# Four-layer graph network on one Trainium2 core: the exponentials' transposes move behind the second product of the second projection

## The diff under test

The transposes of the exponentials leave their place between projections 0 and 1. `split_product` gets a hook, `between`, that it calls ahead of its third product (index 2); projection 1 of the second-layer visits passes the transposes through it. Two of projection 1's nine products now stand ahead of the wait for the exponentials, and seven behind the transposes. The number of products and transposes, their operands and their banks stay as they were. The last phase has L = 1, so no visit there has l = 1.

```diff
-def split_product(pe, out, his, los, rhis, rlos, first=True, close=True, late=None, late_lo=None):
+def split_product(pe, out, his, los, rhis, rlos, first=True, close=True, late=None, late_lo=None, between=None):
...
     for i, (a, b) in enumerate(products):
         if late and i == early:
             pe.wait_ge(*late)
+        if between and i == 2:
+            between()
         last = pe.matmul(out, a, b, start=(first and i == 0), stop=(close and i == len(products) - 1))
     return last
...
-            def project(j, it, l, p, v):
+            def project(j, it, l, p, v, between=None):
...
-                    [w_hi[:, w, c] for c in range(KC)], [w_lo[:, w, c] for c in range(KC)]).then_inc(pj_ready, 1)
+                    [w_hi[:, w, c] for c in range(KC)], [w_lo[:, w, c] for c in range(KC)],
+                    between=between).then_inc(pj_ready, 1)
...
-                if l:
-                    transpose_exps(it, l, p, v)
-                project(1, it, l, p, v)
+                project(1, it, l, p, v, between=(lambda: transpose_exps(it, l, p, v)) if l else None)
```

## What the kernel has to compute

```python
def layer(h, params):
    wl, b_l, ws, b_s, wr, b_r, g, beta = params
    u = jnp.einsum('bid,bjd->bij', h, h) / temper
    a = jax.nn.softmax(u, axis=-1)
    delta = a * adjacency_matrix
    attn = delta / (jnp.sum(delta, axis=-1, keepdims=True) + 1e-10)
    hl = h @ wl.T + b_l
    hs = h @ ws.T + b_s
    hr = h @ wr.T + b_r
    diag_a = jnp.diagonal(attn, axis1=1, axis2=2)
    ctx = jnp.einsum('bij,bjd->bid', attn * upper, hl) + diag_a[..., None] * hs + jnp.einsum('bij,bjd->bid', attn * lower, hr)
    mean = ctx.mean(-1, keepdims=True)
    var = ctx.var(-1, keepdims=True)
    o = (ctx - mean) / jnp.sqrt(var + LN_EPS) * g + beta
    return (jax.nn.relu(o), None)
```

## The kernel as it stood

| | |
|---|---|
| time, median of three runs | 2942.09 us (2941.46 to 2942.94) |
| profiled execution | 2938.71 us, span 2937.0 us |
| TensorE busy in the span | 2855.7 us (97%) |
| VectorE / ScalarE / GpSimd busy | 82% / 66% / 50% |
| TensorE busy from 1400 to 1500 us, inside the second phase | 99.14 of 100 us |
| granted TensorE clock from 1400 to 1500 us | 1.00 |
| products of the projections, mean of one (`w_hi`,`h_lo`) | 337 ns |

### Its profile

One profiled execution on the slowest core, in us unless ns is written; L12 is line 12 of the kernel. 1 busy time (PEld: TensorE's weight loads), 2 busy tenths in 40 slices (PEclk: granted clock), 3 DMA queues, 4 the chain that ended last, 5 costly groups with the idle time before them and its releaser, 6 DMA issues. The chain is left out here.

```text
span 2937.0 us, 67539 instructions
## 1 busy us (share of the span) xinstructions
PE 2855.7 (97%) x21632; PEld 2754.0 (94%) x21632; DVE 2404.7 (82%) x5899; ACT 1924.0 (66%) x4968; POOL 1470.8 (50%) x1446
## 2 busy tenths in 40 slices
PE   8999999999998999999999997999999998999997
PEld 7999999999998999999999997898898997999997
DVE  5887887887887887888788788788888886899998
ACT  4444444444445667667667665888888887777776
POOL 1323323323323554554554553556656555777776
PEclk9999999999999999999999998999999999999998
DMA  5111011011012011011011011111111111222221
GB/s 174 37 43 43 29 43 43 29 43 43 29 44 70 28 38 36 25 39 36 25 39 36 25 38 31 58 50 43 44 50 38 50 50 38 66 62 70 67 62 58
DMA packets 124413, 137.39 MB, mean 47 GB/s; under 512 B 8128, under 2 KB 124352, under 8 KB 124352
## 3 DMA queue, kind: packets, MB, share of 16 engines
q1 hardware_dynamic: 124352, 136.62, 15.2%
HBM read 82.06 MB, written 54.53 MB: 47 GB/s over the span
## 5 line engine op out<-in xcount | busy, mean ns | idle before, releaser
L294 PE MATMUL g_pj<-w_hi,g_h_hi 128*128 128x384 f32 x2112 | 730.0, 346 | 5.2 <-DVE g_h_lo L1249 3.1
L294 PE MATMUL g_pj<-w_hi,g_h_lo 128*128 128x384 f32 x2112 | 712.3, 337 | 0.0
L294 PE MATMUL g_pj<-w_lo,g_h_hi 128*128 128x384 f32 x2112 | 483.5, 337 | 0.0
L294 PEld LDWEIGHTS g_pj<-w_hi,g_h_hi 128*128 128x128 f32 x2112 | 399.0, 189 | 9.2 <-DVE g_h_lo L1249 3.4
L294 PEld LDWEIGHTS g_pj<-w_hi,g_h_lo 128*128 128x128 f32 x2112 | 399.4, 189 | 0.0
L294 PEld LDWEIGHTS g_pj<-w_lo,g_h_hi 128*128 128x128 f32 x2112 | 378.5, 188 | 0.0
L1043 POOL TENSOR_TENSOR g_own<-g_vself,g_bself 128x384 f32<-128x384 f32 x192 | 192.9, 1013 | 217.8 <-ACT g_bself L1121 156.9
L1735 ACT ACTIVATE mh_e_s<-mh_a_s,mh_nb 128x128 f32<-128x128 f32 x768 | 297.0, 394 | 1.6 <-DVE mh_nb L1829 1.6
L294 PE MATMUL g_pj<-g_h_hi,w_hi 128*128 128x256 f32 x1152 | 289.3, 281 | 1.8 <-ACT g_h_hi L528 1.8
L294 PE MATMUL g_pj<-g_h_hi,w_lo 128*128 128x256 f32 x1152 | 288.9, 280 | 0.0
L1115 ACT ACTIVATE g_v_hi<-g_pj 128x384 fp32r<-128x384 f32 x384 | 184.3, 484 | 110.9 <-PE g_pj L294 109.7
(11 more groups left out here) (207 smaller groups left out, 8185.2 us busy)
## 6 DMA issues: line engine op xcount, KB each, us to landing
x<-o SPq DMA_DIRECT2D x96, 384.0 KB, 2.8
xin<-x SPq DMA_DIRECT2D x96, 384.0 KB, 3.6
xin<-in_x SPq DMA_DIRECT2D x32, 384.0 KB, 3.6
out_x<-o SPq DMA_DIRECT2D x32, 384.0 KB, 2.8
adjin<-in_adj SPq DMA_DIRECT2D x64, 128.0 KB, 3.3
adjin<-adj_t SPq DMA_DIRECT2D x64, 128.0 KB, 3.3
adj_t<-g_adj_t SPq DMA_DIRECT2D x32, 128.0 KB, 2.9
raw<-in_L_gnn_W_left SPq DMA_DIRECT2D x3, 576.0 KB, 4.7
```

What stands on the lines that cost most here:

```text
L294: last = pe.matmul(out, a, b, start=(first and i == 0), stop=(close and i == len(products) - 1))
```

## Forecast, written ahead of the run

TensorE was taken to bound the second phase; gains of about 0.25 us (k = 2) and 0.35 us (k = 3) over 16 iterations give 9.6 us, so 2942.1 - 9.6 = 2932.5 us, range 2929 to 2939.

## On the chip

New time over old: 0.9967, so close to no change.

The changed kernel takes 2932.52 us in the median against 2941.46 us for the kernel before in the same series, 8.9 us less: ratio 0.9967, interval [0.9958, 0.9977]. The profiled span fell from 2937.0 to 2928.6 us with the same 67539 instructions. In the stretch from 1400 to 1500 us TensorE's busy time went from 99.14 to 100.00 us, at a granted clock of 1.00 in both kernels.

The account below looks back on a forecast made before the run.

Parts of the forecast that it names:

- The pace and the gap: Second phase: TensorE sets the pace; 0.38 us pass unused ahead of the exponentials' transposes, and two products fill 0.35 us.
- The transposes keep their start: Second-layer visits: TensorE reaches the wait at about 1332.84, just ahead of the release at 1332.87, so the transposes start unchanged.
- Where part of it is given back: Next visit's transposes wait some 0.1 us for normalised rows after k = 2, leaving its gain about 0.25 us.
- The sum: Second phase, 16 iterations: 16 x 0.60 = 9.6 us gained, taking the kernel from 2942.1 to 2932.5 us.

## Review

### Why the prediction was right, and which step of it missed

A visit is one layer for one pair of graphs; the visits k = 0 and 1 of an iteration are the first layer, k = 2 and 3 the second, in which the change acts.

**The pace and the gap: right.** The prediction took TensorE as the engine that sets the second phase's time, and 0.38 us of it as unused in every second-layer visit, ahead of the transposes of the exponentials. The main cause of the 8.9 us gained is that two products, 0.35 us, now run in this gap while ScalarE still computes the exponentials. Three runs show it. With one product in the gap the kernel gained 5.8 us and kept 0.21 us of the stop. With the exponentials made early, by not waiting for the row maximum, the old order took 2926.23 us and its visits fell from 14.13 to 13.69 us. With early exponentials and the change together it took 2927.40 us, so the change gave nothing there. The fall of 0.44 us with early exponentials also shows the stop's whole price: the 0.38 us of the gap and some 0.05 us behind it.

**The transposes keep their start: right.** They come 3.25 us (k = 2) and 3.28 us (k = 3) after the scores' start, before it was 3.28 us. With four products ahead they came later than the exponentials allowed, and the kernel took 2940.14 us, the same as before within the noise (ratio 0.9994, interval 0.9984 to 1.0004).

**Where part of it is given back: right in its sum, missed in its place and parts.** The prediction let the visit k = 2 gain only 0.25 us, because the normalised rows for the next visit's transposes would come 0.1 us late, and k = 3 the full 0.35; for the visit k = 1 it had no term. In the middle of the phase k = 2 gained 0.36 us (14.13 to 13.77), k = 3 gained 0.35 us (14.13 to 13.78), and k = 1 lost 0.09 us (13.47 to 13.56).

The rows did come late in k = 2, and it cost 0.09 us as the timeline shows: 0.03 us ahead of the six transposes (1333.48 instead of about 1333.45) and 0.06 us in them (0.63 us instead of 0.57 to the next product). The size is the forecast one by luck: the prediction let TensorE take up the rows 0.13 us after their end, and it did so after 0.06 us (1333.42 to 1333.48); the slower run of the transposes was not in it.

What k = 2 gained beyond the forecast is of the size that k = 1 lost. The scores of k = 2 start later by that 0.09 us, but its exponentials do not: they end 3.06 us after the scores' start, before it was 3.15. So the two products fill the gap whole, the transposes start 0.03 us earlier against the scores, and the product behind them follows after 0.14 us instead of 0.19. In k = 3 the exponentials end 3.15 us after the scores as before, the transposes still wait a little, and the visit gains the 0.35 us of two products and no more. The ends of the phase bear this out: in iterations 0 and 15 k = 1 did not grow so, the exponentials came no earlier, and k = 2 gained 0.26 and 0.25 us, as predicted. No run held k = 1 back by itself.

The loss in k = 1 lies ahead of its projection 4, which waits for a PSUM bank that VectorE frees. In the changed kernel:

```profile
1319.67 0.82 PE L1451 MATMUL g_tp<-ident,work 128*128 128x128 f32 x6
1319.72 0.53 DVE L1274 TENSOR_TENSOR g_v_lo<-g_pj,g_v_hi 128x384 fp32r<-128x384 f32 x1
...
1320.31 0.44 PE L296 MATMUL g_pj<-w_hi,g_h_hi 128*128 128x384 f32 x1
```

VectorE's second low part (the low half of a projection, which it reads from the bank) is done at 1320.25, so the product starts at 1320.31 and not at 1320.24, 0.57 us after the transposes. The next product then comes after 0.28 us (1320.59) instead of 0.26. VectorE is late because the work behind the exponentials' transposes kept its distance from the visit's start while the rest of the visit became shorter. In the visit k = 3 GpSimd's rows for the residual sum end later against the next visit, and VectorE waits longer for them before it takes that sum; the first row is the changed kernel's, the second that of the kernel before, in the same iteration:

```profile
1351.53 1.06 DVE L1337 SCALAR_TENSOR_TENSOR y<-work,xres 128x768 f32<-128x768 f32 x1 [0.67 <-POOL work L1037]
```

```profile
1355.80 1.06 DVE L1335 SCALAR_TENSOR_TENSOR y<-work,xres 128x768 f32<-128x768 f32 x1 [0.30 <-POOL work L1035]
```

The first starts 1.67 us ahead of the next visit's scores (1353.20), the second 2.05 us (1357.85). VectorE carries the lag through k = 0 into k = 1, where its second low part ends 8.17 us after the scores' start instead of 7.82; TensorE is there at 8.15. The runs bear it out by size: with one product ahead, and with early exponentials in the old order, the residual sum started 1.88 and 1.89 us ahead in the median, the low part ended at 7.97 us, and k = 1 kept its 13.47 us. With the two products, with late or early exponentials, the residual sum started 1.70 and 1.68 us ahead and k = 1 took 13.57 and 13.56 us. With four products it was 1.34 us, and k = 0 and k = 1 took 13.77 and 13.64 us. The two runs with early exponentials differ only in the transposes' place, 2.90 or 3.25 us after the scores; k = 3 took 13.69 us in both, and k = 1 grew in the second alone. So the later place of the transposes against the visit's end brings the loss; the links in between are read from rows, and none was undone by a run of its own.

**The sum.** Predicted were 16 x 0.60 = 9.6 us and 2932.5 us. An iteration in the middle shrank by 0.61 us in the median: k = 1 and k = 2 together gave 0.26 us where 0.25 was forecast for k = 2, and k = 3 its 0.35. That the time of 2932.52 us agrees so closely is luck: 8.9 us were saved and not 9.6, as iteration 1 gave only 0.24 us, and the prediction started from 2942.1 us, where the kernel before took 2941.46 us in the series of the result.

### What to carry to other kernels

Where an in-order engine that sets the pace stops for another engine's result, move independent work ahead of the wait, as much as fits between its arrival and the release and no more: here one product gained 5.8 us, two 8.9 us, and four nothing, since the result's consumers were then started late. Read the gap by starts (0.38 us), not by the modelled idle time (0.22 us). A visit that becomes shorter brings the next deadline nearer for all work that kept its place, so look at the slack of every engine in the following visits too, not only behind the moved instructions. Removing the wait itself, with the row maximum left out of the exponentials and nothing moved, gained 15.3 us; that is more than filling it gained, but it gives up the softmax's guard against large scores.

### What the runs showed of the hardware

A wait that is missed by little cost more than the delay here. When the rows were 0.03 us late, the six transposes took 0.63 us to the next product instead of 0.57; when the exponentials were in time, the product behind the two transposes came after 0.14 us instead of 0.19. The weight loads differ in the same places, though no run shows that they are the cause: in a running stream the transposes' load starts 0.17 us ahead of its matmul (1325.10 and 1325.27), behind a wait both start together (1333.48). The Trainium skill, "TensorE: Matmul & The Clock Gate", section "Step-by-step: what each phase is for", says that the next weights are loaded while the present matmul runs. The trace agrees where the engine is not waiting, by those 0.17 us, and shows the lead lost where it is.

A small operation of VectorE lasted until one of GpSimd had ended. In the kernel before, VectorE's addition of two columns (`g_den`) started while GpSimd added 384 columns, took 0.57 us and ended 0.02 us after it:

```profile
1328.03 1.01 POOL L1043 TENSOR_TENSOR g_own<-g_vself,g_bself 128x384 f32<-128x384 f32 x1 [2.78 <-ACT g_bself L1121]
...
1328.49 0.57 DVE L1284 TENSOR_TENSOR g_den<-g_part,g_dself 128x2 f32<-128x2 f32 x1
```

In all 32 cases of the second phase in which it started during such an addition it ended 0.02 us after it; where it was quickest it took 0.16 us. It stands ahead of the row maximum on VectorE, so 0.41 us, about the size of the gap, may be lost there before the exponentials can start; no run moved GpSimd's addition. In the k = 2 visits of the changed kernel GpSimd's addition ended 0.64 us ahead of the scores instead of 0.55, which goes with the exponentials' 0.09 us.
